# A cross-attention and mixture-of-experts kernel: x and the query weights in one transfer, and three changes of order

## The chip, the cores and the metric

The kernel runs on one core of one Trainium2 chip, in one launch. The metric is the device time of the execution in microseconds (us). The core has five engines with instruction streams of their own: PE (TensorE, with PEld for its weight loads), DVE (VectorE), ACT (ScalarE), POOL (GpSimd) and SP (SyncE, which issues nearly all transfers here). They meet at semaphores that the kernel's text names.

## The reference

All is float32. There are 8 items of 56 tokens with 256 features, for each item a context of 1500 rows, and 8 experts with 512 hidden features.

```python
x = x + _L0_xattn_ref(_layernorm(x), mask, ctx, ctx, wq, wk, wv, wo)
#   q, k_new, v_new = x @ wq.T, x @ wk.T, x @ wv.T
#   k = concat([ctx, k_new]); v = concat([ctx, v_new])
#   out = softmax(q @ k.T / 16) @ v @ wo.T
x = x + _L0_ffn_ref(_layernorm(x), router_w, gate_w, up_w, down_w)
#   probs = softmax(x @ router_w.T); w = probs kept up to a sum of 0.9, sorted by size
#   out = sum over e of ((silu(x @ gate_w[e].T) * (x @ up_w[e].T)) @ down_w[e].T) * w[:, e]
```

The mask is all false and isn't used.

## The kernel before

Tokens are worked on in four pairs of items (`PAIRS`, 112 tokens each), 448 tokens (`TOK`) in all; `EARLY` is the first half of them (pairs 0 and 1), `LATE` the second.

The head. POOL makes constants. PE runs `WARM` matmuls of 128x128 on the constant `average` (L874), which compute nothing that is used. SP issues `wq` (L302), `x` into `x0` (L303) and then the context. PE waits for `wq_in`, takes the mean of the query weights' columns (`query_weight_mean`, L884) so that the layer norm's mean can be left out of the projection, DVE subtracts it (L635), PE waits for `x_in`, transposes the raw tokens (`tokens_transposed`, L866 and L880), ACT copies them (L436), and PE projects the queries (L893). DVE computes the layer norm beside it; its scale comes into the softmax later.

The attention. For each pair, PE computes the scores against the context held by columns (`ring`, L1098), then the new keys (L1119), DVE and ACT do the softmax, PE transposes the probabilities (L866, L1143) and multiplies them with the context held by rows (`rows`, L1070) one pair later. The context comes twice, by columns in 3 parts for each item (`load_columns(b, part)`, 3 buffers, so item b from 3 on waits for the scores of an earlier pair, L312) and by rows in 3 parts (`load_rows(b, part)`, 4 buffers, from item 4 on waiting for `pv_ps`, L318). The scores of a pair start with part 0 of both its items.

The experts. Weights come as 3 MB for each expert (`load_first` for expert 0 in three pieces, `load_expert` for the others). ACT and DVE split each into two parts (`split_hi`, L430, into `whi`; `split_lo`, L682, into `wlo`), and each product is three passes on PE: hi x hi, lo x hi, hi x lo (`expert_in`, L964). A step s is one chunk of 128 hidden features of one expert: `gate(s)`, `up(s)`, ACT's silu (L503), DVE's product (`gated`, L781), the weighting by the router (`weighted`, L794 and L797, with `wbs`), hidden hi and lo (`hidden_hi` L510, `hidden_lo` L803), and `down(s)` (L1000). The first 8 steps are half steps: expert 0 for the early tokens (s = 0 to 3) and for the late ones (4 to 7), so that the experts can start before the attention of the last two pairs is done. Full steps follow from s = 8.

The router. Its weights of a token are made by DVE (`router_weights`, which ends in `w16` and `rw8`, L676). `router_rows(g)` transposes them on PE for the early (g = 0) or late (g = 1) tokens, ACT copies them to `w16T` and `w32T` (L515, L518), `weight_rows(e, ...)` (L1033) spreads an expert's row over all partitions into `wb_ps`, and ACT copies that to `wbs[e]` (L522). Experts 2 to 7 get theirs by a broadcasting transfer.

Order. Nothing plans it: every engine runs its list as the text has it, and SP issues in its own order, standing at a wait with everything behind it. The order of PE in the late chain is written out in L1156 to L1216, that of ACT in L524 to L576, that of DVE in L807 to L855, that of the loads in L342 to L387. Banks that matter: `score_col[0..2]` for half steps, in turn; `ob` and `mb` for the two `router_rows`; `tail` for the late tokens' transposes and for `wb_ps`; `gate(s)` of a half step waits for `sw_done` of step s-3, `gate(8)` for that of step 5, and `up(8)` for `wb_ready` 1.

Of the kernel before, what the change touches and what calls it, by code (L numbers as in the profile page):

```python
# [21 lines left out]
F32 = mybir.dt.float32  # L22
# [6 lines left out]
P = 128  # L29
B, SQ, D = 8, 56, 256  # L30
# [3 lines left out]
PAIRS = B // 2  # L34
KD = D // P
CH = 12
CP = KV // CH
SB = 3
# [4 lines left out]
PT = 2 * SQ  # L43
# [16 lines left out]
MASKED = -3.0e38  # L60
WARM = 10
AVERAGE_STEPS, IDENT_STEPS, CONSTS = 1, 3, 12
USED = HALF + SQ


def build(nc, x, wproj, rw, ctx_t, ctx_n, wffn, out):
    with ExitStack() as ctx:
        def sb(name, shape, dt=F32):
            return ctx.enter_context(nc.sbuf_tensor(name, shape, dt))
# [4 lines left out]
        def sem(name):  # L74
            return ctx.enter_context(nc.semaphore(name))
# [40 lines left out]
        with nc.sbuf_tensor("first", [P, WCOLS], F32) as first:  # L116
# [4 lines left out]
                      for i in range(2)]  # L121
        x0 = sb("x0", [P, PAIRS, D])
        x1 = x0
# [4 lines left out]
        vn = sb("vn", [P, PAIRS, D])  # L128
        with nc.sbuf_tensor("wq", [P, KD, D], F32) as wq:
            pass  # L130
        wo_hi = sb("wo_hi", [P, KD, D], F32R)
# [3 lines left out]
        wkv = sb("wkv", [P, 2, KD, D])  # L135
# [52 lines left out]

        x_in, wq_in, wp_in, wo_in, rw_in = sem("x_in"), sem("wq_in"), sem("wp_in"), sem("wo_in"), sem("rw_in")
        rws_ready = sem("rws_ready")  # L190
# [109 lines left out]
        def _(sp):  # L300

            sp.dma_start(wq[:, :, :], wproj[:, 0]).then_inc(wq_in, 16)  # L302
            sp.dma_start(x0[:, :, :], x).then_inc(x_in, 16)  # L303

# [21 lines left out]
            def load_first(piece):  # L326

                c = (slice(0, 2 * CCOLS), slice(2 * CCOLS, 3 * CCOLS), slice(3 * CCOLS, WCOLS))[piece]
                sp.dma_start(first[:, c], wffn[0][:, c]).then_inc(first_in[piece], 16)
# [15 lines left out]

            sp.dma_start(wkv[:, :, :, :], wproj[:, 1:3]).then_inc(wp_in, 16)
            for part in range(SB):
# [4 lines left out]
            for part in range(SB):  # L352
                load_columns(3, part)
            sp.dma_start(wo[:, :, :], wproj[:, 3]).then_inc(wo_in, 16)
            sp.dma_start(rws[:, :, :], rw).then_inc(rw_in, 16)
# [6 lines left out]
            for part in range(SB):  # L362
                for b in (2, 3):
                    load_rows(b, part)
            for b in (6, 7):
                for part in range(SB):
                    load_columns(b, part)
            for part in range(SB):
                for b in (4, 5):
                    load_rows(b, part)  # L370
            load_first(0)
            for part in range(SB):
                for b in (6, 7):
                    load_rows(b, part)
            load_first(1)
            load_first(2)
# [206 lines left out]
        def _(dve):  # L583
# [47 lines left out]

            dve.wait_ge(wq_in, 16)
            dve.wait_ge(wq_mean_ps, 1)
            mean = wq_mean.rearrange("p (a d) -> p a d", a=1).broadcast_to([P, KD, D])
            dve.tensor_tensor(wq[:, :, :], wq[:, :, :], mean, ALU.subtract).then_inc(wq_ready, 1)  # L635
            dve.wait_ge(x_in, 16)
            layernorm(x0, 0, PAIRS, xn_ready)
# [224 lines left out]
        def _(pe):  # L862
# [70 lines left out]

            pe.wait_ge(wq_in, 16)
            query_weight_mean()
            pe.wait_ge(x_in, 16)
            tokens_transposed(0)
# [49 lines left out]
            def gate_up(s):  # L987
                gate(s)
                up(s)
# [174 lines left out]
            attention_transposed(PAIRS - 1)  # L1164
            up(0)
            output_projection(3)
            router_rows(0)
            gate_up(1)
# [21 lines left out]
            down(2)  # L1190
            down(3)
            pe.wait_ge(rmax_ready, 3)
            router_rows(1)
            gate_up(7)
            pe.wait_ge(w16T_ready, 2)
            weight_rows(0, wb_ps[:, LATE], LATE)
            gate_up(8)
            pe.wait_ge(wb_ready, 2)
# [53 lines left out]
```

## Time and profile before

| | us |
|---|---|
| median of 3 runs (lowest to highest) | 204.45 (204.41 to 204.56) |
| the profiled execution | 204.11 |
| its span | 202.3 |
| PE busy | 197.0 (97%) |
| DVE, ACT busy | 135.6 (67%), 91.5 (45%) |
| DMA from HBM | 39.03 MB, mean 195 GB/s |

The page cuts the span in 40 slices of 5.06 us:

```profile
PE   8999999999999999999999999999999999999993
DVE  0675553347548897976868787878778787876643
ACT  2333635305305576575543635445363545544250
PEclk9999999999999999999999999999999999999999
DMA  4999999999999999400989494591799500000003
```

A digit is the busy share in tenths. The transfers fill slices 2 to 16: in that time the context and the first experts come at about 410 GB/s. PE is busy in all slices but the last. Busy PE is not PE at its peak, as the ends of matmuls are modelled. A matmul in float32 is written as two records, each of them two passes; a start-to-start distance tells more than a duration, since a duration has the pipeline's depth in it.

### The profile page before, as it was taken

How to read it: one execution, taken by the hardware profiler on the slowest of the kernel's cores; microseconds unless marked ns; L12 is line 12 of the kernel's file. 1: busy time of each engine (PE TensorE's matmuls, PEld its weight loads, DVE VectorE, ACT ScalarE, POOL GpSimd, SP SyncE). 2: the span in 40 equal slices, each digit the busy share in tenths (PEclk: the TensorE clock that was granted, in tenths of full speed). 3: DMA queues.
4: the chain of work that ended last, by engine and by line, in shares of the span. 5: the costliest groups of instructions: out<-in, count | busy, mean ns of one | idle time of the engine just before them, and what ended most of it. 6: DMA issues, size and time to landing. Idle time of an engine off the chain costs nothing.

```text
span 202.3 us, 3393 instructions
## 1 busy us (share of the span) xinstructions
PE 197.0 (97%) x1219; PEld 162.4 (80%) x1219; DVE 135.6 (67%) x311; ACT 91.5 (45%) x189; POOL 5.0 (2%) x16
## 2 busy tenths in 40 slices
PE   8999999999999999999999999999999999999993
PEld 8846746646555768998999999999999999999993
DVE  0675553347548897976868787878778787876643
ACT  2333635305305576575543635445363545544250
POOL 7200000000000000000000000000000000000000
PEclk9999999999999999999999999999999999999999
DMA  4999999999999999400989494591799500000003
GB/s 150 410 412 411 407 402 408 407 408 407 408 413 408 408 415 418 202 2 1 29 198 168 101 247 20 174 175 11 235 120 28 22 5 0 0 0 0 3 0 91
DMA packets 11456, 41.09 MB, mean 203 GB/s; under 512 B 1392, under 2 KB 2608, under 8 KB 11440
## 3 DMA queue, kind: packets, MB, share of 16 engines
q1 hardware_dynamic: 11312, 40.76, 65.1%
q8 instruction: 10, 0.16, 0.3%
q10 hardware_dynamic: 128, 0.11, 0.2%
q14 instruction: 6, 0.05, 0.1%
HBM read 39.03 MB, written 0.46 MB: 195 GB/s over the span
## 4 chain that ended last, share of the span: by engine, by line
PE 92%; ACT 3%; DVE 2%; issue 1%; POOL 0%; POOLq 0%
PE scores L964 29%; PE ptb L1000 17%; PE ob L1070 10%; PE scores L1098 10%; PE ob L964 8%; PE ptb L866 2%; PE tail L874 2%; PE mb L1058 2%; PE scores L866 1%; PE tail L1119 1%; PE ob L1081 1%; PE ptb L927 1%; ACT probs L482 1%; PE ptb L893 1%; DVE rows L859 1%; PE ob L917 1%
## 5 line engine op out<-in xcount | busy, mean ns | idle before, releaser
L510 ACT CAST hhi<-rows 128x448 fp32r<-128x448 f32 (+1 forms) x33 | 18.2, 555 | 50.9 <-DVE rows L797 46.6
L803 DVE TENSOR_TENSOR hlo<-rows,hhi 128x448 fp32r<-128x448 f32 (+1 forms) x33 | 20.1, 611 | 19.4 <-ACT hhi L510 19.1
L964 PE MATMUL scores<-x2hi,whi 128*128 128x448 f32 (+1 forms) x116 | 30.5, 344 | 0.1
L964 PE MATMUL scores<-x2lo,whi 128*128 128x448 f32 (+1 forms) x116 | 29.9, 339 | 0.0
L964 PE MATMUL scores<-x2hi,wlo 128*128 128x448 f32 (+1 forms) x116 | 29.7, 337 | 0.0
L682 DVE TENSOR_TENSOR wlo<-ring,whi 128x768 fp32r<-128x768 f32 x28 | 26.8, 957 | 2.5
L1000 PE MATMUL ptb<-hhi,wlo 128*128 128x448 f32 (+1 forms) x68 | 23.3, 342 | 0.0
L430 ACT CAST whi<-ring 128x768 fp32r<-128x768 f32 x28 | 23.3, 831 | 0.0
L1000 PE MATMUL ptb<-hlo,whi 128*128 128x448 f32 (+1 forms) x68 | 23.2, 341 | 0.0
L1000 PE MATMUL ptb<-hhi,whi 128*128 128x448 f32 (+1 forms) x68 | 23.2, 341 | 0.0
L964 PEld LDWEIGHTS scores<-x2hi,whi 128*128 128x128 f32 x116 | 20.3, 188 | 2.2 <-issue 0.9
L1070 PE MATMUL ob<-rows,probsT 125*56 125x256 f32 x192 | 21.7, 380 | 0.0
L964 PEld LDWEIGHTS scores<-x2lo,whi 128*128 128x128 f32 x116 | 20.6, 189 | 1.1
L964 PEld LDWEIGHTS scores<-x2hi,wlo 128*128 128x128 f32 x116 | 20.6, 189 | 1.0
L1098 PE MATMUL scores<-ring,qT 128*64 128x500 f32 x96 | 21.2, 587 | 0.0
L503 ACT ACTIVATE rows<-scores 128x448 f32<-128x448 f32 (+1 forms) x36 | 17.9, 498 | 4.5 <-PE scores L964 4.3
L1070 PEld LDWEIGHTS ob<-rows,probsT 125*56 125x56 f32 x192 | 12.8, 130 | 7.2 <-issue 0.3
L797 DVE TENSOR_TENSOR rows<-rows 128x448 f32<-128x448 f32 (+1 forms) x29 | 17.6, 608 | 0.9
L1098 PEld LDWEIGHTS scores<-ring,qT 128*64 128x64 f32 x96 | 6.4, 137 | 11.2 <-issue 10.8
L482 ACT ACTIVATE probs<-scores,nm,sq 128x500 f32<-128x500 f32 x12 | 9.1, 765 | 13.3 <-DVE nm L750 13.3
L720 DVE TENSOR_REDUCE mx<-scores 128x1 f32<-128x500 f32 x12 | 8.1, 679 | 10.1 <-PE scores L1098 10.1
L781 DVE TENSOR_TENSOR rows<-rows,scores 128x448 f32<-128x448 f32 (+1 forms) x22 | 11.5, 531 | 4.4 <-PE scores L964 2.9
(219 smaller groups left out, 266.6 us busy)
## 6 DMA issues: line engine op xcount, KB each, us to landing
rows<-ctx_n SPq DMA_DIRECT2D x24, 512.0 KB, 13.1
ring<-ctx_t SPq DMA_DIRECT2D x24, 500.0 KB, 9.1
ring<-wffn SPq DMA_DIRECT2D x14, 768.0 KB, 8.9
rows<-w32T SPq DMA_DIRECT2D x6, 224.0 KB, 11.3
first<-wffn SPq DMA_DIRECT2D x1, 768.0 KB, 16.3
first<-wffn SPq DMA_DIRECT2D x2, 384.0 KB, 15.8
x<-xp SPq DMA_DIRECT2D x1, 512.0 KB, 5.1
wkv<-wproj SPq DMA_DIRECT2D x1, 512.0 KB, 10.3
```

The source lines that it names most:

```text
L430: act.copy(whi[u // IC % 2][:, chunk_cols(u)], packed(u)).then_inc(whi_done, 1)
L482: act.activation(probs[:, j * SC:(j + 1) * SC], score_bank(j), ACT.Exp, bias=nm[:, n:n + 1], scale=sq[:, n:n + 1], accum_out=rs[:, 4 * n + ...
L503: act.activation(sil[s % 2][:, STEPS[s][1]], gate_bank(s), ACT.Silu).then_inc(silu_done, 1)
L510: act.copy(hhi[b % 2][:, t], hid[b % 2][:, t]).then_inc(hhi_done, 1)
L682: dve.tensor_tensor(wlo[u // IC % 2][:, chunk_cols(u)], packed(u), whi[u // IC % 2][:, chunk_cols(u)].bitcast(F32), ALU.subtract).then_inc ...
L781: dve.tensor_tensor(sw_of(s), sil[s % 2][:, t], up_bank(s), ALU.mult).then_inc(sw_done, 1)
L797: dve.tensor_tensor(hid[b % 2][:, t], sw_of(s)[:, t], wbs[e][:, t], ALU.mult).then_inc(hid_done, 1)
L803: dve.tensor_tensor(hlo[b % 2][:, t], hid[b % 2][:, t], hhi[b % 2][:, t].bitcast(F32), ALU.subtract).then_inc(hlo_done, 1)
L964: ins = mm(dst, w[k], xx[:, k, t], start=n == 0, stop=n == 3 * KD - 1)
L1000: ins = mm(y_ps[m][:, t], w[m], h[b % 2][:, c], start=s == 0 and i == 0, stop=s == LAST - 2 and i == 2, skip_group_check=True)
L1070: mm(ob[h * HALF:h * HALF + SQ, 0:D], probsT[0:CP, c * PT + h * SQ:c * PT + (h + 1) * SQ], rows[(2 * o + h) % NSLOTS][0:CP, c * D:(c + 1) ...
L1098: ins = mm(scores[h * HALF:(h + 1) * HALF, j * BANK:j * BANK + SC], qT[:, k, n * PT + h * SQ:n * PT + h * SQ + HALF], ring[(2 * n + h) % T ...
```

## The change

`x` and the query weights are laid side by side by the host in one tensor `xw` of 128 rows of 6 x 256 values, 6,144 bytes each, and come as one transfer into one tile `front`, of which `x0` and `wq` are views. One semaphore `front_in` takes the place of `x_in` and `wq_in`; PE and DVE wait for it where they waited for `wq_in`. `wproj` holds the other three projections. Nine warm-up matmuls instead of ten.

Three changes of order: the columns of items 6 and 7 are issued part by part instead of item by item; the first piece of expert 0's weights is issued behind part 0 of the rows of items 6 and 7 instead of ahead of them; in PE's late chain `router_rows(0)` comes ahead of `output_projection(3)`, and `router_rows(1)` and `weight_rows(0, LATE)` come one gate later than before, between the gate and the up of steps 7 and 8.

```diff
--- before.py
+++ after.py
@@ -58,12 +58,12 @@
 EPS = 1e-5
 TOP_P = 0.9
 MASKED = -3.0e38
-WARM = 10
+WARM = 9
 AVERAGE_STEPS, IDENT_STEPS, CONSTS = 1, 3, 12
 USED = HALF + SQ
 
 
-def build(nc, x, wproj, rw, ctx_t, ctx_n, wffn, out):
+def build(nc, xw, wproj, rw, ctx_t, ctx_n, wffn, out):
     with ExitStack() as ctx:
         def sb(name, shape, dt=F32):
             return ctx.enter_context(nc.sbuf_tensor(name, shape, dt))
@@ -119,15 +119,14 @@
         xhi, xlo = [w.rearrange("p (k t) -> p k t", k=KD) for w in (whi[1][:, 0:KD * TOK], whi[1][:, KD * TOK:2 * KD * TOK])]
         kvhi, kvlo = [wlo[1][:, i * 2 * KD * D:(i + 1) * 2 * KD * D].rearrange("p (w k d) -> p w k d", w=2, k=KD)
                       for i in range(2)]
-        x0 = sb("x0", [P, PAIRS, D])
+        front = sb("front", [P, (PAIRS + KD) * D])
+        x0, wq = [front[:, lo * D:hi * D].rearrange("p (n d) -> p n d", d=D) for lo, hi in ((0, PAIRS), (PAIRS, PAIRS + KD))]
         x1 = x0
         xn = sb("xn", [P, PAIRS, D])
         xnT = sb("xnT", [P, KD, TOK])
         qT = sb("qT", [P, KD, TOK + HALF - SQ])
         kT = sb("kT", [P, KD, TOK])
         vn = sb("vn", [P, PAIRS, D])
-        with nc.sbuf_tensor("wq", [P, KD, D], F32) as wq:
-            pass
         wo_hi = sb("wo_hi", [P, KD, D], F32R)
         with nc.sbuf_tensor("wo", [P, KD, D], F32) as wo:
             pass
@@ -186,7 +185,7 @@
         idle = sb("idle", [P, 1])
 
 
-        x_in, wq_in, wp_in, wo_in, rw_in = sem("x_in"), sem("wq_in"), sem("wp_in"), sem("wo_in"), sem("rw_in")
+        front_in, wp_in, wo_in, rw_in = sem("front_in"), sem("wp_in"), sem("wo_in"), sem("rw_in")
         rws_ready = sem("rws_ready")
         first_in = [sem(f"first_in_{piece}") for piece in range(3)]
         wo_hi_ready, wo_lo_ready, oT_lo_ready = sem("wo_hi_ready"), sem("wo_lo_ready"), sem("oT_lo_ready")
@@ -299,8 +298,7 @@
         @block.sync
         def _(sp):
 
-            sp.dma_start(wq[:, :, :], wproj[:, 0]).then_inc(wq_in, 16)
-            sp.dma_start(x0[:, :, :], x).then_inc(x_in, 16)
+            sp.dma_start(front[:, :], xw).then_inc(front_in, 16)
 
             def load_ring(item, src, part):
                 c = ring_parts(item)[part]
@@ -343,7 +341,7 @@
                 for b in (0, 1):
                     load_columns(b, part)
 
-            sp.dma_start(wkv[:, :, :, :], wproj[:, 1:3]).then_inc(wp_in, 16)
+            sp.dma_start(wkv[:, :, :, :], wproj[:, 0:2]).then_inc(wp_in, 16)
             for part in range(SB):
                 load_columns(2, part)
             load_rows(0, 0)
@@ -351,7 +349,7 @@
             load_rows(0, 1)
             for part in range(SB):
                 load_columns(3, part)
-            sp.dma_start(wo[:, :, :], wproj[:, 3]).then_inc(wo_in, 16)
+            sp.dma_start(wo[:, :, :], wproj[:, 2]).then_inc(wo_in, 16)
             sp.dma_start(rws[:, :, :], rw).then_inc(rw_in, 16)
             for b, part in ((1, 1), (0, 2), (1, 2)):
                 load_rows(b, part)
@@ -362,16 +360,17 @@
             for part in range(SB):
                 for b in (2, 3):
                     load_rows(b, part)
-            for b in (6, 7):
-                for part in range(SB):
+            for part in range(SB):
+                for b in (6, 7):
                     load_columns(b, part)
             for part in range(SB):
                 for b in (4, 5):
                     load_rows(b, part)
-            load_first(0)
             for part in range(SB):
                 for b in (6, 7):
                     load_rows(b, part)
+                if part == 0:
+                    load_first(0)
             load_first(1)
             load_first(2)
             load_expert(1, 0)
@@ -629,11 +628,10 @@
                 aggregate(lo, hi)
                 normalize(src, lo, hi, ready)
 
-            dve.wait_ge(wq_in, 16)
+            dve.wait_ge(front_in, 16)
             dve.wait_ge(wq_mean_ps, 1)
             mean = wq_mean.rearrange("p (a d) -> p a d", a=1).broadcast_to([P, KD, D])
             dve.tensor_tensor(wq[:, :, :], wq[:, :, :], mean, ALU.subtract).then_inc(wq_ready, 1)
-            dve.wait_ge(x_in, 16)
             layernorm(x0, 0, PAIRS, xn_ready)
 
             def router_max(r):
@@ -931,9 +929,8 @@
                     ins.then_inc(v_ps, 1)
 
 
-            pe.wait_ge(wq_in, 16)
+            pe.wait_ge(front_in, 16)
             query_weight_mean()
-            pe.wait_ge(x_in, 16)
             tokens_transposed(0)
             tokens_transposed(1)
             pe.wait_ge(wq_ready, 1)
@@ -1163,8 +1160,8 @@
             gate(0)
             attention_transposed(PAIRS - 1)
             up(0)
+            router_rows(0)
             output_projection(3)
-            router_rows(0)
             gate_up(1)
             pe.wait_ge(w16T_ready, 1)
             pe.wait_ge(w32T_ready, 1)
@@ -1189,12 +1186,14 @@
             gate_up(6)
             down(2)
             down(3)
+            gate(7)
             pe.wait_ge(rmax_ready, 3)
             router_rows(1)
-            gate_up(7)
+            up(7)
+            gate(8)
             pe.wait_ge(w16T_ready, 2)
             weight_rows(0, wb_ps[:, LATE], LATE)
-            gate_up(8)
+            up(8)
             pe.wait_ge(wb_ready, 2)
             weight_rows(1, wb_ps, ALL)
             gate_up(9)
@@ -1224,10 +1223,12 @@
 
     x = np.asarray(x)
     ctx = np.asarray(ctx_2048)
-    xp = np.zeros((P, PAIRS, D), x.dtype)
-    xp[:PT] = x.reshape(PAIRS, PT, D).transpose(1, 0, 2)
-    proj = np.stack([np.asarray(w).T.reshape(KD, P, D).transpose(1, 0, 2)
-                     for w in (L0_xattn_wq, L0_xattn_wk, L0_xattn_wv, L0_xattn_wo)], axis=1)
+    wq, *others = [np.asarray(w).T.reshape(KD, P, D).transpose(1, 0, 2)
+                   for w in (L0_xattn_wq, L0_xattn_wk, L0_xattn_wv, L0_xattn_wo)]
+    xw = np.zeros((P, PAIRS + KD, D), x.dtype)
+    xw[:PT, :PAIRS] = x.reshape(PAIRS, PT, D).transpose(1, 0, 2)
+    xw[:, PAIRS:] = wq
+    proj = np.stack(others, axis=1)
     router = np.asarray(L0_ffn_router_w).T.reshape(KD, P, E).transpose(1, 0, 2)
     ctx_t = ctx.reshape(B, CP, SB, GC, KD, P).transpose(0, 5, 2, 4, 3, 1).reshape(B, P, KD * KV)
     ctx_n = np.zeros((B, P, CH * D), ctx.dtype)
@@ -1240,7 +1241,7 @@
     down = np.asarray(L0_ffn_down_w).reshape(E, D, IC, P).transpose(0, 3, 2, 1)
     wffn = np.concatenate([by_chunk(L0_ffn_gate_w), by_chunk(L0_ffn_up_w), down], axis=3).reshape(E, P, WCOLS)
 
-    arrays = {"xp": xp, "wproj": proj, "router": router,
+    arrays = {"xw": xw.reshape(P, (PAIRS + KD) * D), "wproj": proj, "router": router,
               "ctx_t": ctx_t, "ctx_n": ctx_n, "wffn": wffn}
     arrays = {k: np.ascontiguousarray(v) for k, v in arrays.items()}
     nc = bacc.Bacc("TRN2", target_bir_lowering=False, num_devices=1)
```

## Rows read from the trace of the kernel before

**Rows 1.** The page, part 1: busy us (share of the span) x instructions

```profile
PE 197.0 (97%) x1219; PEld 162.4 (80%) x1219; DVE 135.6 (67%) x311; ACT 91.5 (45%) x189; POOL 5.0 (2%) x16
```

**Rows 2.** Waits of TensorE, whole span: us in total, times, longest us

```profile
PE mb L1058 <- DVE oT_lo L706: 0.3, 1, 0.3
PE mb L866 <- DVE w L676: 0.2, 1, 0.2
PE ob L893 <- ACT rows L436: 0.2, 1, 0.2
```

**Rows 3.** Timeline of TensorE, head: start us, us, line, operation, records

```profile
4.99 0.63 PE L874 MATMUL tail<-average 128*128 128x128 f32 x2
...
5.42 1.22 PE L884 MATMUL mb<-wq,average 128*128 128x256 f32 x4
...
5.83 0.81 PE L884 MATMUL mb<-wq,average 128*128 128x256 f32 x3
```

**Rows 4.** DMA issues: tile<-tensor, KB each, median us from issue to landing

```profile
x<-xp SPq DMA_DIRECT2D x1, 512.0 KB, 5.1
...
wq<-wproj SPq DMA_DIRECT2D x1, 256.0 KB, 4.3
```

**Rows 5.** Timeline of SP's queue, head

```profile
0.74 0.40 SPq L302 DMA_DIRECT2D wq<-wproj  x1
1.20 0.41 SPq L303 DMA_DIRECT2D x<-xp  x1
```

**Rows 6.** Stretches: busy us of each engine, granted clock, DMA share, GB/s

```profile
2.00:4.00 2.00, 2.00 (x12) 2.00 (x11) 0.00 (x0) 0.02 (x1) 1.59 (x6) 1.00 0.55 169
...
114.80:116.80 2.00, 2.00 (x11) 1.87 (x11) 1.27 (x2) 1.74 (x3) 0.00 (x0) 1.00 0.83 289
```

**Rows 7.** Line L307, loads of 768 KB issued at 113.7 and at 127.8

```profile
DMA to landing us min/median/max: 4.3/4.3/4.3
...
DMA to landing us min/median/max: 4.5/4.5/4.5
```

**Rows 8.** Timeline of TensorE from up(0) to gate_up(1)

```profile
76.27 0.38 PE L964 MATMUL scores<-x2lo,whi 128*128 128x224 f32 x2
76.94 0.46 PE L1058 MATMUL mb<-wo_hi,oT_hi 128*112 128x256 f32 x2 [0.28 <-DVE oT_lo L706]
...
77.71 0.36 PE L866 MATMUL ob<-ident,w 112*16 112x112 f32 x2
...
78.03 0.35 PE L964 MATMUL scores<-x2hi,whi 128*128 128x224 f32 x1
```

**Rows 9.** Timelines of DVE and of TensorE at the late tokens

```profile
80.96 0.74 DVE L622 TENSOR_SCALAR xn<-x,mv,nr 112x256 f32<-112x256 f32 x2
...
81.93 0.55 PE L866 MATMUL tail<-ident,xn 112*128 112x112 f32 x4
```

**Rows 10.** Timeline of TensorE around router_rows(1)

```profile
90.79 0.27 PE L1000 MATMUL ptb<-hhi,wlo 128*128 128x224 f32 x1
91.30 0.35 PE L866 MATMUL mb<-ident,w 112*16 112x112 f32 x2 [0.24 <-DVE w L676]
...
91.61 0.46 PE L964 MATMUL scores<-x2hi,whi 128*128 128x224 f32 x2
...
93.12 0.36 PE L1033 MATMUL tail<-w16T,sel 16*128 16x224 f32 x1
```

**Rows 11.** Line L307, columns issued from 35.29 (first line) and from 44.11 (second)

```profile
DMA to landing us min/median/max: 13.6/14.3/15.1
...
DMA to landing us min/median/max: 8.5/9.4/10.1
```

**Rows 12.** The chain that ended last, in order of time: start us, us, what

```profile
53.11 5.18 PE scores L1098 x24
```

**Rows 13.** Line L320, rows of items 6 and 7, issued 51.15 to 56.27

```profile
DMA to landing us min/median/max: 14.8/15.7/16.1
```

**Rows 14.** Timeline of ACT, first split of an expert's weights

```profile
68.17 1.59 ACT L430 CAST whi<-first 128x768 fp32r<-128x768 f32 x2
```

## Prediction

> **What bounds the kernel now.** I read the share of busy time first: TensorE (PE) is busy 197.0 of 202.3 us [rows 1], DVE 67%, ACT 45%. A transfer or another engine matters only where it makes PE wait or where the end hangs on it. The list of PE's waits is short: besides the first constant 0.3 us for `oT_lo`, 0.2 for the router weights `w`, 0.2 for ACT's copy of transposed tokens [rows 2]. No wait for a transfer is among them. So an edit can win only what PE loses at these stops, plus what the head before the first real matmul holds.
>
> The head: PE runs the ten warm-up matmuls (L874) until the query weights are there. They are 20 records, 0.22 us apart; the last two start at 4.99 and 5.21, and the mean of the weights (L884) follows at 5.42 with no idle between [rows 3]. The clock has to be read from durations here, since the column of the granted clock shows 1.00 from the start [rows 6]: a mean record of 256 columns costs 0.41 (5.42 to 5.83), the three behind it 0.22 each up to 6.48 [rows 3]. That is the 1.2 GHz level and then the 2.4 GHz level, and the engine had worked without a gap since 0.99 when it rose. `wq` landed at 0.74 + 4.3 = 5.04, `x` at 1.20 + 5.1 = 6.30 [rows 4, 5]; the transposes of `x` start at 6.48, right behind the mean. So both arrivals are covered, `wq` by the warm-up and `x` by the mean, with 0.1 to 0.2 us to spare.
>
> **One transfer for x and wq, nine warm-ups.** The bytes stay the same: 786,432. One issue goes away, and as two issues stand 0.46 us apart [rows 5], every later one of the first stretch is 0.46 earlier. The mean now waits for all the bytes. When have they landed? Three loads of the very same shape (128 rows of 6,144 bytes, from SP, on an idle queue) stand in the trace, issued at 113.67, 127.76 and 141.83; they land 4.3, 4.5 and 4.5 us later [rows 7] (the third row is like the second). Bounds: by `wq`, a third of the bytes, not before 5.04; by `x`, the last byte of the same sum, 6.30 [rows 4, 5]. I take the equal shape: 0.74 + 4.3 to 4.5 is 5.04 to 5.24, say 5.15. How busy the DMA engines are agrees: in 2 to 4 us 0.55 of their time for 169 GB/s, in the two us after the first packet of the mid-kernel load 0.83 for 289 [rows 6]. Starting up loses time in both places, and with fewer, larger packets it loses less.
>
> PE is through nine warm-ups at 4.99. A landing at 5.15 lets it start near 5.25, and a start from standstill costs about 0.1 more at the low clock, since no weight load has run ahead behind the matmul before. So the mean starts in effect at 5.35 against 5.42. Of time won before 5.83 only half counts if the clock rises where it did, because the work that moves there would have run at the high level. Gain 0.05; bounds: free at 4.99 with no start cost gives 0.43 / 2 = 0.21, a landing at 5.3 costs 0.1. From there DVE's subtraction, ACT's copies and the projections follow at fixed distances, so the shift is carried on whole.
>
> One rule of the Trainium skill speaks for more. "DMA: Bandwidth & Descriptors", section "Anatomy of one DMA — SWDGE (gpsimd) path", fits a transfer as about 2.0 us plus bytes / 436e3. By that, an estimate, the front takes 2.0 + 1.8 = 3.8 us and lands at 4.54. The trace disagrees for `wq`: 4.3 measured, 2.6 by the fit.
>
> **router_rows(0) ahead of output_projection(3).** The last pair of `up(0)` starts at 76.27; pairs stand 0.22 apart, so PE can issue again at 76.49, while the projection waits for `oT_lo` until 76.94 [rows 8]. The small transposes cost 77.71 to 78.03, 0.32 us [rows 8], and their input is long there (74.3). They fit into the 0.45, the projection still starts at 76.94, and `gate_up(1)` behind it starts 0.32 earlier. What is late next: the transposes of tokens 2 and 3 wait for `xn`, and its chain (residual, statistics, the steps of the inverse root on DVE) begins at the projection, which doesn't move. `xn` ends at 80.96 + 0.74 = 81.70, PE started at 81.93 [rows 9]. After a release by DVE, PE takes 0.14 at the other stops, with two waits in front perhaps 0.2. So PE, now there at 81.61, starts between 81.84 and 81.93: of the 0.32 there remain 0 to 0.09, and the rest becomes a new idle of some 0.25. I take 0.05.
>
> **router_rows(1) behind gate(7), weight_rows(0) behind gate(8).** PE's last matmul before the stop starts at 90.79; these stand 0.11 apart, so it is free at 90.90, and `router_rows(1)` starts at 91.30 when DVE's `w` is there [rows 10]. `gate(7)` is half of 91.61 to 93.12, 0.75 us [rows 10]; it needs only the bank that gating of step 4 freed at 85.7. It fills the gap, and by its end `w` is some 0.4 old. That removes 0.40. Moving `weight_rows` wins nothing itself. New behind them: ACT's `w16T` copy comes 0.3 later, and `gate(8)`, 1.2 us at full width, covers it; ACT's copy of the weights (94.21 now) comes near 94.2 again, since `weight_rows` moves to 93.9 but ACT has its split behind it already; DVE waits for that copy as today. `gate(8)` at 92.6 needs a gating that ends at 91.4; `down(4)` is at 98.9 and its `hlo` ended at 96.6. Without these covers each would be a stop of PE of the same length as the lateness. Gain 0.40; bounds 0.24, the idle alone, and 0.45.
>
> **Order of the loads.** With the queue full, the transfers of 500 KB land 1.27 us apart. Columns (6, part) are issued from 35.29 and land 13.6 to 15.1 us later, at 48.89 to 51.34; (7, part) wait for the ninth scores, are issued from 44.11 and land at 52.61, 53.88 and 55.07 [rows 11]. Now (7,0) stands second, and (6,1) and (6,2) wait behind it on SP until 44.11. At that time 4.8 us of transfers are still under way (48.89 - 44.11) and five issues take 2.4 us, so the stream stays fed: (7,0) lands at 50.1, (6,1) and (7,1) by 52.6, the last at 55.07. PE wants the parts at 53.11 [rows 12], 54.84 and 56.56: the least spare grows from 0.5 to 1.5. Rows of 4 and 5 are issued 1 us later with 7 us queued ahead: no change at landing. Rows (6,0) and (7,0), today landing at 65.95 and 67.22 [rows 13], come 1.9 earlier, because `first(0)` is behind them; PE wants them at 67.66. `first(0)` lands at 67.2 instead of 64.66, and ACT wants it at 68.17 [rows 14]. All this costs and wins nothing, because nobody waited. If the stream did run dry before 48.8, PE would stand at 53.11 for what is missing. The tightest spare left is rows (7,2), 72.37 [rows 13] against 72.6.
>
> **Sum.** 0.05 + 0.05 + 0.40 = 0.50 us. The profiled execution takes 204.11 (span 202.30 and 1.81 around it), so 203.61 there. It lies 0.34 below the median of the runs, 204.45, so 203.95 for the median. A measurement of this kernel can tell about 0.2% from no change, 0.41 us: the limits are 204.04 and 204.86. This case's own range, from the terms' bounds: 203.7 to 204.3.
>
> **The rivals.**
> - The head gives more. If the front lands before 4.99, PE is never idle, and 0.21 counts instead of 0.05: 203.8, and 203.65 with the other terms at their good ends. Against it: three equal loads at 4.3 or more, and `wq` alone at 4.3 [rows 4, 7]. The Trainium skill's fit above is for it.
> - The late chain gives back what it takes: the idle at 90.9 returns as a wait for ACT or DVE in front of `up(8)` or `gate_up(9)`, where ACT has copy, silu, split and weights in a closer row. 0.1 remains: 204.35. Against it: spares of 1.2 us (gating for `gate(8)`) and 2.3 (`hlo`).
> - The front lands late, slower than before. Today's 256 packets bring their last byte at 6.30 though the engines are busy only 0.55 in 2 to 4 us [rows 6]. If that loss goes by time and not by packets, the front lands between 0.74 + 5.1 = 5.84 and 6.30, PE starts up to 0.98 later than 5.42, and the time is 204.45 + 0.98 - 0.45 = 205.0 (205.6 if three more mean records run at the low level, 0.2 each). It makes the change slower than before from a landing at about 5.8. Against it: the same shape mid-kernel.
> - The new idle of 0.2 to 0.3 us behind the warm-up delays the rise of the clock. If it came only after the transposes, three mean records and eight transposes (5.83 to 7.26) would take twice as long: +1.43, 205.4. For it: the trace shows the rise only after unbroken work. In "TensorE: Matmul & The Clock Gate", Part 1, the Trainium skill calls the throttled clock the default that activity releases; whether so short a break matters, no row here shows.
>
> **How the numbers follow.** Likeliest case 50%, the head gives more 18%, given back 15%, late landing 11%, late clock 6%. Faster by over 0.2%: seven tenths of the first, whose middle is only 0.09 below the limit, all of the second, 2 in 100 from the others: 0.55. Slower: late landing but for its mildest part, and late clock: 0.16. Within: 0.29. Range 203.55 to 204.7: 2 in 100 below it, the two slow cases, 16 in 100, above it.
>
> **What would show it.** Landing of `front` 4.3 to 4.5 us after issue; PE idle about 0.2 before L884, with one or two long records; the stop before L1058 gone, a new one of about 0.25 before the transposes into `tail`; the stop for `w` L676 gone and none new up to 105 us; still no transfer among PE's waits. I am wrong if the front lands before 5.0 or after 5.4, if records of the transposes run at the low level, or if PE stops between `gate(8)` and `down(4)`.

## Result and profile after

The changed kernel takes 203.53 us (median, 203.31 to 203.69), the kernel before on the same chip 204.50 (204.35 to 205.02). The ratio is 0.9947, 95% interval 0.9934 to 0.9960: 1.0 us faster, where 0.50 was forecast, and just below the range (203.55). A second comparison on another occasion gave 203.52 and 0.9962 (0.9949 to 0.9975).

The profiled executions alone would have told another story: 204.11 before and 203.69 after, spans 202.3 and 201.9, a difference of 0.42. So 0.5 us of the gain is not in the pair of traces that one compares first. That is the main thing to explain.

The page after the change, parts 1 and 2 (the lines that answer to [rows 1] and to the table of slices):

```profile
PE 196.8 (98%) x1217; PEld 161.9 (80%) x1217; DVE 135.4 (67%) x311; ACT 91.5 (45%) x189; POOL 5.1 (3%) x16
PE   8999999999999999999999999999999999999993
DVE  0675553347448897976967787878778687876543
DMA  6999999999999999400889594592799600000003
```

Shares and slices are the same to within a digit, except that the transfers' first slice has 6 in place of 4. The waits of TensorE:

```profile
PE ob L891 <- ACT rows L435: 0.2, 1, 0.2
PE scores L961 <- issue: 0.2, 1, 0.2
```

Beside the first constant, of [rows 2] the waits for `oT_lo` and `w` are gone, ACT's copy stays with 0.2, and 0.20 in front of `gate(4)` is on the list now (there was about 0.15 at that place before, too little for the list). The head, as the timeline of TensorE (start us, us, line, operation, records) has it:

```profile
5.34 1.31 PE L882 MATMUL mb<-front,average 128*128 128x256 f32 x4
6.49 0.55 PE L864 MATMUL ptb<-ident,front 112*128 112x112 f32 x4
...
7.62 0.99 PE L891 MATMUL ob<-rows,front 128*128 128x224 f32 x4 [0.20 <-ACT rows L435]
```

and the DMA issues (KB, median us to landing) and the stretch from 2 to 4 us (busy us of PE, PEld, DVE, ACT, POOL, then granted clock, DMA share, GB/s):

```profile
front<-xw SPq DMA_DIRECT2D x1, 768.0 KB, 4.5
```

```profile
2.00:4.00 2.00, 2.00 (x12) 2.00 (x11) 0.00 (x0) 0.03 (x1) 1.59 (x6) 1.00 0.93 361
```

The engines move 361 GB/s where they moved 169 [rows 6]. `front` lands at 0.74 + 4.5 = 5.24, inside the 5.04 to 5.24 taken from [rows 7]. In this execution the transposes start at 6.49, where they started at 6.48 before, and the projection at 7.62 against 7.61: between these two traces the head won nothing. The late chain (timeline of TensorE):

```profile
76.50 0.36 PE L864 MATMUL ob<-ident,w 112*16 112x112 f32 x2
...
76.95 0.46 PE L1055 MATMUL mb<-wo_hi,oT_hi 128*112 128x256 f32 x2
...
77.72 0.38 PE L961 MATMUL scores<-x2hi,whi 128*128 128x224 f32 x2
...
81.76 0.60 PE L864 MATMUL tail<-ident,xn 112*128 112x112 f32 x4
...
83.24 0.46 PE L961 MATMUL scores<-x2hi,whi 128*128 128x224 f32 x2 [0.20 <-issue]
...
85.36 0.35 PE L997 MATMUL ptb<-hhi,whi 128*128 128x224 f32 x1
...
90.80 0.39 PE L961 MATMUL scores<-x2hi,whi 128*128 128x224 f32 x2
...
91.47 0.35 PE L864 MATMUL mb<-ident,w 112*16 112x112 f32 x2
...
104.75 0.56 PE L961 MATMUL scores<-x2hi,whi 128*128 128x448 f32 x2
```

`router_rows(0)` fits in front of the projection, which stays at 76.95 (76.94 in [rows 8]); `gate_up(1)` starts at 77.72 instead of 78.03. At the transposes into `tail` 0.17 of this is left (81.76 against 81.93, [rows 9]), at `down(0)` 0.11 (85.36 against 85.47). `gate(7)` starts at 90.80 where PE was free at 90.90 and then stood until 91.30 [rows 10]. The first full step's gate behind `down(8)` starts at 104.75 instead of 105.24: 0.49, and from there both traces run in step to the end.

The columns of items 6 and 7, five of which now go out behind the wait at 44.1 (line L305):

```profile
DMA to landing us min/median/max: 5.3/7.0/8.3
```

They land at 49.4 to 54.4, with PE in need of them from 53.12 on. The stream did not run dry.

### The profile page after: what moved, and what is told of

The parts are those of the page before. It is cut to its first block, busy times and chain, and to the rows that moved or that the text cites. A ratio compares the mean times of both kernels' runs of the same rounds, so it can differ in the third digit from the quotient of the medians.

```text
span 201.9 us, 3388 instructions
## 1 busy us (share of the span) xinstructions
PE 196.8 (98%) x1217; PEld 161.9 (80%) x1217; DVE 135.4 (67%) x311; ACT 91.5 (45%) x189; POOL 5.1 (3%) x16
## 4 chain that ended last, share of the span: by engine, by line
PE 93%; DMA 2%; ACT 1%; DVE 1%; issue 1%; DVEq 0%
PE scores L961 30%; PE ptb L997 18%; PE ob L1067 10%; PE scores L1095 10%; PE ob L961 8%; PE ptb L864 2%; DMA front<-xw 2%; PE mb L1055 2%; PE scores L864 1%; PE tail L1116 1%; PE ob L1078 1%; PE ptb L925 1%; ACT probs L481 1%; PE ptb L891 1%; DVE rows L857 1%; PE ob L915 1%
```

## Experiments

All ratios are against the kernel before on the same chip, with 95% intervals.

**The parts one by one.** First the head alone (e1: `front`, nine warm-ups, the three old orders):

```diff
-            sp.dma_start(wq[:, :, :], wproj[:, 0]).then_inc(wq_in, 16)
-            sp.dma_start(x0[:, :, :], x).then_inc(x_in, 16)
+            sp.dma_start(front[:, :], xw).then_inc(front_in, 16)
```

> The front transfer and nine warm-ups, none of the three changes of order. The profiled executions showed the first real matmul work at the same time before and after (queries' projection at 7.61 and 7.62), but the medians differ by 0.97 us and the profiled executions by 0.42. Theory H (the missing 0.5 us is in the head, in executions whose two small transfers land later than in the profiled one): ratio 0.9976, about 0.5 us faster than the kernel before. Rival L (it is in the order of the loads): no difference, ratio 1.000. Rival N (it is scatter of the kernel before between executions): no difference, 1.000. In the trace: front lands 4.5 us after issue, PE idle 0.1 to 0.4 before the mean, no wait of PE for a transfer after that.

204.04 us, 0.9979 (0.9969 to 0.9989). The head gives 0.45. The two moves of the late chain alone (e2):

```diff
             up(0)
+            router_rows(0)
             output_projection(3)
-            router_rows(0)
...
+            gate(7)
             pe.wait_ge(rmax_ready, 3)
             router_rows(1)
-            gate_up(7)
+            up(7)
+            gate(8)
             pe.wait_ge(w16T_ready, 2)
             weight_rows(0, wb_ps[:, LATE], LATE)
-            gate_up(8)
+            up(8)
```

> Only the changes of order in PE's late chain (router_rows(0) ahead of output_projection(3), router_rows(1) behind gate(7), weight_rows behind gate(8)); head and loads as before. All theories: 0.45 to 0.5 us faster, ratio 0.9978, as the traces show 0.07 us won at gate(4) and 0.49 at the first full step. If H and L both fall and the chain alone gives 0.9 us (ratio 0.9955), the extra is in the chain's interplay with loads that the profiled execution doesn't show.

204.02 us, 0.9978 (0.9969 to 0.9987): 0.47. The orders of the loads alone (e3):

```diff
-            for b in (6, 7):
-                for part in range(SB):
+            for part in range(SB):
+                for b in (6, 7):
                     load_columns(b, part)
...
-            load_first(0)
             for part in range(SB):
                 for b in (6, 7):
                     load_rows(b, part)
+                if part == 0:
+                    load_first(0)
```

> Only the changes of order among the loads (columns of items 6 and 7 part by part, first piece of expert 0 behind part 0 of the rows of 6 and 7); head and late chain as before. Theory L (in most executions the stream runs a little later than in the profiled one, and the spares of 0.5, 0.44 and 0.2 us at columns (7,0), rows (7,0) and rows (7,2) are not there, so PE waits): 0.5 us faster, ratio 0.9976. H and N: ratio 1.000.

204.49 us, 1.0003 (0.9994 to 1.0012): nothing. And the changed kernel again beside them (e0, no edit):

> The whole change once more, on the chip of the three single parts, to see whether the parts add up. If the earlier result holds: ratio 0.995, 1.0 us faster. Rival N (the earlier runs of the kernel before were scattered high): 0.45 to 0.5 us faster, ratio 0.9977.

203.52 us (203.39 to 204.26; two of its eight executions took 204.25 and 204.26, and no trace shows why). 0.45 + 0.47 + 0 is 0.92, the whole gives 0.97 here: the parts add up. The missing 0.5 us is the head's (theory H), not the loads' (L), and it is not scatter (N).

The traces of e2 and e3 have the head of the kernel before, in other executions, and show it. Timeline of TensorE and DMA issues of e2, then of e3:

```profile
5.65 1.75 PE L884 MATMUL mb<-wq,average 128*128 128x256 f32 x4
...
8.36 0.99 PE L893 MATMUL ob<-rows,wq 128*128 128x224 f32 x4 [0.20 <-ACT rows L436]
```

```profile
x<-xp SPq DMA_DIRECT2D x1, 512.0 KB, 5.6
...
wq<-wproj SPq DMA_DIRECT2D x1, 256.0 KB, 4.8
```

```profile
5.70 1.10 PE L885 MATMUL mb<-wq,average 128*128 128x256 f32 x4 [0.63 <-DMA wq<-wproj]
...
8.04 0.99 PE L894 MATMUL ob<-rows,wq 128*128 128x224 f32 x4 [0.20 <-ACT rows L437]
```

```profile
2.00:4.00 2.00, 2.00 (x11) 2.00 (x11) 0.00 (x0) 0.02 (x1) 1.59 (x6) 1.00 0.53 125
```

`x` lands at 1.20 + 5.6 = 6.80, not at 6.30, and `wq` at 5.5, not at 5.04; the projection starts at 8.04 (e3) and 8.36 (e2), not at 7.61. In the traces of e4, e5 and e7, which have the loads of the same head, `x` lands at 6.7, 6.6 and 6.9. The profiled execution of the kernel before was the earliest of six.

In e3, e4 and e7 PE waits 0.5 to 0.7 us for `wq` and then for `x`. In e2 and e5 it goes another way: the mean starts only 0.1 to 0.2 late, but its records run at the low level until about 7 (1.75 us for the four in e2), so the mean still covers `x`. Both ways the projection starts at 7.92 or later.

With `front` the landing is 5.1 to 5.2 in all four traces of after, e0, e1 and e6, and the projection starts at 7.34 (e1), 7.35 (e6), 7.41 (e0) and 7.62 (after). The middle of the six is 8.07, the middle of the four 7.38: 0.7 us, of which the medians show 0.45. The traced executions are not the median ones, and that explains the difference. Behind the start of the projection hardly anything varies: the profiled execution's time less that start is 196.50 to 196.58 in before, e1, e3, e6 and e7, and 196.05 to 196.07 in after, e0 and e2, which have the new late chain. By that, an estimate, the medians of 204.50 and 204.04 (e1) stand for a projection at about 7.96 and 7.48, 0.48 apart. The profiled execution of the kernel before, with 7.61, lay about 0.3 ahead of its usual head: nearly all of the 0.34 that it lay below the median.

**Warm-ups.** e1 with ten (e6), and the kernel before with nine (e7):

```diff
-WARM = 9
+WARM = 10
```

> As e1, but with ten warm-up matmuls. Theory F (the gain of the head is the earlier last byte: 5.2 instead of 6.8): the mean starts at 5.42 instead of 5.3, 0.05 to 0.1 us lost against e1, ratio 0.9982. Rival W (the tenth warm-up in PE's way was the cost): the whole 0.45 us is gone, ratio 1.000.

204.10 us, 0.9973 (0.9961 to 0.9984), like e1. The mean starts at 5.28 in its trace, not at 5.42, as the last warm-ups already ran at the high level.

```diff
-WARM = 10
+WARM = 9
```

> The kernel before with nine warm-up matmuls and nothing else. Theory F: the mean waits for wq (5.0 to 5.5) and the transposes for x (6.3 to 6.8) anyway: no difference, ratio 1.000. Rival W: 0.4 us faster, ratio 0.998. A third outcome, slower by up to 0.5 us, would say that the idle behind the warm-up delays the rise of the clock.

204.52 us, 0.9996 (0.9985 to 1.0007). The tenth warm-up is worth nothing either way; F holds and W falls.

**What makes the last byte early?** Packet size and the number of issues were the two candidates. First e1 with the one transfer cut into packets of 2,048 bytes (e9):

```diff
-            sp.dma_start(front[:, :], xw).then_inc(front_in, 16)
+            sp.dma_start(front.rearrange("p (a c) -> p a c", a=3), xw[:, :, 0:512]).then_inc(front_in, 16)
...
-    arrays = {"xw": xw.reshape(P, (PAIRS + KD) * D), "wproj": proj, "router": router,
+    arrays = {"xw": np.pad(xw.reshape(P, 3, 512), ((0, 0), (0, 0), (0, 64))), "wproj": proj, "router": router,
```

> As e1 (front transfer, nine warm-ups, old orders), but the source has a gap after every 2,048 bytes, so that the one transfer is made of 384 packets of 2,048 bytes. Theory P (the slow stretch from 2 to 4 us goes by the number of packets: 125 GB/s with packets of 2,048 and 4,096, 338 with 6,144): front lands at 6.8 or later, not at 5.2, PE idles 1.5 us or more before the mean, and the time is 1 to 2 us above e1, ratio 1.003 to 1.008. Rival I (the gain comes from one issue in place of two): front lands at 5.2, ratio 0.998 as e1.

205.28 us, 1.0029 (1.0003 to 1.0054), executions from 204.37 to 206.43. The landing fits neither theory:

```profile
front<-xw SPq DMA_DIRECT2D x1, 768.0 KB, 4.9
```

```profile
2.00:4.00 2.00, 2.00 (x12) 2.00 (x11) 0.00 (x0) 0.02 (x1) 1.59 (x6) 1.00 0.74 232
```

```profile
5.79 2.05 PE L881 MATMUL mb<-front,average 128*128 128x256 f32 x4 [0.59 <-DMA front<-xw]
7.63 0.95 PE L863 MATMUL ptb<-ident,front 112*128 112x112 f32 x4
```

384 packets are in at 5.64, 1.2 earlier than the 256 packets of the kernel before in e2. So size costs at most some 0.4 us against `front`, and P falls as the main cause. The median stands between two groups of executions: six took 204.37 to 204.64, six 205.93 to 206.43. The first group is 0.4 above e1, as the landing is. The trace is of the second (206.09), and its last two lines show what made it slow: PE idles 0.59 behind nine warm-ups, and then the mean's four records take 2.05 us and the transposes run at the low level too (see below). Then e1 with two transfers of 64 rows each (e8):

```diff
-            sp.dma_start(front[:, :], xw).then_inc(front_in, 16)
+            for rows_half in (slice(0, HALF), slice(HALF, P)):
+                sp.dma_start(front[rows_half, :], xw[rows_half, :]).then_inc(front_in, 16)
```

> As e1, but the front is issued as two transfers of 64 rows each, with the same 6,144 byte packets (128 in all). Theory P: lands within 0.3 us of e1's 5.2, as the second issue stands 0.46 us later but the packets are as few; ratio 0.998 to 0.999. Rival I: two issues bring back the old landing, 6.3 to 6.8 as x had, ratio 1.000 or above.

206.08 us, 1.0064 (1.0041 to 1.0087). The second half lands at 6.57, as theory I had it, but not by I's mechanism:

```profile
2.00:4.00 2.00, 2.00 (x12) 2.00 (x11) 0.00 (x0) 0.02 (x1) 1.59 (x6) 1.00 0.98 246
```

The engines are busy all the time (0.98) and still move only 246 GB/s, against 0.93 and 361 for the one transfer of 128 rows. The transfers of 64 rows each were slower in themselves here, so this run does not tell I from P.

The third candidate is the place in memory. In the kernel before, `wq` is the first quarter of `wproj`'s rows: a piece of 2,048 bytes every 8,192. The change packs it anew, and that can be had without the single transfer, in the kernel before (e10):

```diff
-            sp.dma_start(wq[:, :, :], wproj[:, 0]).then_inc(wq_in, 16)
+            sp.dma_start(wq[:, :, :], wqx).then_inc(wq_in, 16)
...
-    arrays = {"xp": xp, "wproj": proj, "router": router,
+    arrays = {"xp": xp, "wqx": proj[:, 0], "wproj": proj, "router": router,
```

> The kernel before, with the query weights in a tensor of their own (rows of 2,048 bytes next to each other) instead of as the first quarter of rows of 8,192 bytes; still two transfers, 2,048 and 4,096 byte packets. Theory S (what slows the start is how wq lies in memory, one piece of 2,048 bytes every 8,192): wq lands near 4.9 and x near 5.6 instead of 5.5 and 6.8, DMA rate in 2 to 4 us well above 125 GB/s, ratio 0.998. Rival I (two issues) and rival P (256 packets): nothing changes, x at 6.3 to 6.9, ratio 1.000.

203.94 us, 0.9981 (0.9968 to 0.9994).

```profile
x<-xp SPq DMA_DIRECT2D x1, 512.0 KB, 3.7
...
wq<-wqx SPq DMA_DIRECT2D x1, 256.0 KB, 2.7
```

```profile
2.00:4.00 2.00, 2.00 (x12) 2.00 (x11) 0.00 (x0) 0.03 (x1) 1.58 (x6) 1.00 0.99 314
```

`wq` lands at 3.44 and `x` at 4.90, with two issues and the packets of before; the rate from 2 to 4 us is 314 GB/s against 121 to 169 in the kernels that read `wq` from `wproj`. The same from the other side, e1 with two transfers out of `xw` (e11):

```diff
-            sp.dma_start(front[:, :], xw).then_inc(front_in, 16)
+            sp.dma_start(front[:, PAIRS * D:], xw[:, PAIRS * D:]).then_inc(front_in, 16)
+            sp.dma_start(front[:, 0:PAIRS * D], xw[:, 0:PAIRS * D]).then_inc(x_in, 16)
```

> As e1, but the one tensor xw is fetched by two transfers, first its last 2,048 bytes of each row (wq), then its first 4,096 (x), each with its own semaphore, so packets and issues are those of the kernel before and only the place in memory is that of e1. S: x lands near 5.6, ratio 0.998 to 0.999. I and P: x lands at 6.3 to 6.9 as before, ratio 1.000 with the idle before the mean of 0.1 to 0.6 us.

203.93 us, 0.9978 (0.9965 to 0.9990); wq's columns land at 3.54, x's at 4.79. S holds. Here 2,048 byte pieces every 6,144 bytes cost nothing, so the fault is not simply a gap between pieces; whether it is the 8,192 or something else about `wproj`'s place was not tried and stays open. The single transfer that the change is named for is 0.4 us slower to land than two (5.2 against 4.8), and its larger packets are not the main thing that helped.

**The late chain's two moves apart.** The second alone (e4):

```diff
+            gate(7)
             pe.wait_ge(rmax_ready, 3)
             router_rows(1)
-            gate_up(7)
+            up(7)
+            gate(8)
...
-            gate_up(8)
+            up(8)
```

> The kernel before with router_rows(1) behind gate(7) and weight_rows(0) behind gate(8) alone. By the terms of the sum: 0.40 us faster, ratio 0.9980; the stop before the transposes of the router weights is gone. Rival: the chain's 0.47 us needs both moves, and this alone gives 0.24 or less, ratio 0.9988 or above.

204.07 us against 204.45, 0.9984 (0.9975 to 0.9992): 0.38 by the medians, 0.33 by the ratio. The stop for `w` is gone from the list of waits. The first alone (e5):

```diff
-            output_projection(3)
             router_rows(0)
+            output_projection(3)
```

> The kernel before with router_rows(0) ahead of output_projection(3) alone. By the terms of the sum: 0.05 us faster (0 to 0.09), ratio 0.9998; of 0.32 us won before the projection the rest is a new wait of about 0.25 us before the transposes into tail. Rival: the whole 0.32 stays, ratio 0.9984.

204.25 us, 0.9993 (0.9984 to 1.0002): 0.2 by the medians, 0.14 by the ratio, not clear of nothing. The trace can tell more, if the head's scatter is taken out by counting from the start of the output projection (timeline of TensorE):

```profile
77.59 0.46 PE L1058 MATMUL mb<-wo_hi,oT_hi 128*112 128x256 f32 x2
...
82.41 0.60 PE L866 MATMUL tail<-ident,xn 112*128 112x112 f32 x4
```

The transposes into `tail` start 4.82 behind it, 4.82 and 4.81 in e2 and in the changed kernel, and 4.99, 5.00 and 4.99 in the kernel before, e3 and e4, which have the old order. So 0.17 of the 0.32 is there at the transposes, and 0.12 behind them: `gate_up` starts 0.37 after the transposes now and 0.32 before (81.93 to 82.25), as PE starts them from standstill. The first matmul of `down(8)`, 104.02 in the kernel before, stands 27.08 behind the projection there and in e3, 26.95 in e5, 26.69 in e4, 26.57 in e2 and 26.58 after. That is 0.13 for the first move, 0.39 for the second and 0.51 for both.

**Why bytes 0.4 us earlier don't show in the median, and the clock.** In e10 all is there at 4.90, and yet:

```profile
5.42 1.91 PE L884 MATMUL mb<-wq,average 128*128 128x256 f32 x4
7.13 0.59 PE L866 MATMUL ptb<-ident,x 112*128 112x112 f32 x4
```

The mean starts right behind the ten warm-ups and then takes 1.91 us for its four records (in [rows 3] one took 0.41 and three 0.22): the clock rose only near 7.1. In the trace of e12 (below) it rose within the warm-ups:

```profile
3.71 1.09 PE L874 MATMUL tail<-average 128*128 128x128 f32 x6
```

Six warm-up records start at 3.71 and the mean follows at 4.64; at the 0.21 apart of the low level it would be 5.00, and from 4.31 on they stand 0.11 apart. With no break in PE's work the rise is thus seen at about 4.1 (e11), 4.2 (e12), 5.8 (before) and 7.1 (e10): it moves between executions by 3 us. The trace of e10 is its slowest execution of twelve (204.83, projection at 8.30), that of e11 its fastest of twelve (203.21, projection at 6.56), though their bytes land within 0.1 us of each other. The 1.6 us between them lie in the head, and the clock's level is what differs there.

The next kernels have the two transfers of e11 with all orders of the changed kernel (e12, nine warm-ups), and then fewer warm-ups:

> The changed kernel, but xw fetched by two transfers (wq's columns first, then x's), each with its semaphore; nine warm-ups. If the parts add up (0.47 for the late chain, 0.52 for this head): 203.5, ratio 0.9955, like the changed kernel. The mean starts at 4.99 at the earliest, x lands at 4.8.

203.42 us (202.75 to 204.08), 0.9959 (0.9943 to 0.9974): as forecast. In the trace, the fastest of the six, the mean starts at 4.64, earlier than 4.99, by the early rise of the clock.

```diff
-WARM = 9
+WARM = 8
```

> As e12 with eight warm-ups: the mean can start at 4.54. W: a third of the way to e13, 0.2 us faster than e12, ratio 0.9945. K: as e12.

203.25 us (202.76 to 203.32), 0.9933 (0.9921 to 0.9945).

```diff
-WARM = 9
+WARM = 6
```

> As e12 with six warm-ups, so the mean can start at 3.65 (0.99 + 6 x 0.443), just behind wq at 3.5; at the low clock its four records end at 5.3, behind x at 4.8, so PE has no idle. Theory W (the warm-ups stand in the way): 1.33 us less work at the low clock, of which half or more counts: 0.5 to 1.0 us faster than e12, 202.5 to 203.0, ratio 0.991 to 0.993. Rival K (the moment of the clock's rise sets the head, whatever the work before it): the work before the rise is at the low clock anyway, gain 0.66 at most where the rise comes late, and none if less work before it makes it come later: ratio 0.9955 or higher.

203.29 us (202.80 to 203.66), 0.9942 (0.9929 to 0.9955). Fewer warm-ups give 0.17 (eight) and 0.13 (six) below e12 by the medians of five and six executions; all three intervals overlap, so even that is not shown to be a gain. W's 0.5 to 1.0 for six did not come, though the bytes are there. The trace of e13 has the mean at 3.73, but all four records at the low clock, while that of e12 has it at 4.64 at the high one:

```profile
3.73 2.05 PE L884 MATMUL mb<-front,average 128*128 128x256 f32 x4
...
7.05 0.99 PE L893 MATMUL ob<-rows,front 128*128 128x224 f32 x4
```

```profile
4.64 1.03 PE L884 MATMUL mb<-front,average 128*128 128x256 f32 x4
...
6.64 1.00 PE L893 MATMUL ob<-rows,front 128*128 128x224 f32 x4 [0.20 <-ACT rows L436]
```

So in e13 the earlier start was paid at the low level until the clock rose. The spread of the executions is 1.3 us with nine warm-ups (e12), 0.6 with eight and 0.9 with six, of five or six executions each. Last, the six warm-ups in front of the single transfer, the changed kernel otherwise:

```diff
-WARM = 9
+WARM = 6
```

> The changed kernel (one transfer, landing at 5.2) with six warm-ups: PE idles from 3.65 to 5.3. If an idle of 1.6 us before the real work costs the clock nothing, the time is that of the changed kernel, 203.5, ratio 0.9955. If the clock's rise is delayed in part of the executions (as with the idle of 0.6 in e9, where it came at 10.7, and 1.9 in e8, where it fell back from 7.7 to 11.1), the median is 1 to 3 us higher, ratio 1.000 to 1.01, with a wide scatter.

205.00 us (203.46 to 206.13), 1.0015 (0.9991 to 1.0040).

```profile
5.31 2.04 PE L882 MATMUL mb<-front,average 128*128 128x256 f32 x4 [1.38 <-DMA front<-xw]
7.14 0.95 PE L864 MATMUL ptb<-ident,front 112*128 112x112 f32 x4
```

Here PE stands 1.4 us behind six warm-ups. Compared with the changed kernel's 203.5 the median is 1.5 us up and the scatter 2.7 us, while the landing is the same. Three of the twelve executions took 203.46 to 203.56, as if the break cost nothing, and nine 204.65 to 206.13. In the trace (204.65) the mean and the first transposes are at the low level; that this makes the median is an inference from one trace each of e14 and e9, which both show it. A break does not always do it: e7 has one of 0.54 us behind nine warm-ups, nearly that of e9, and its mean runs at the high level but for the start:

```profile
5.75 1.10 PE L884 MATMUL mb<-wq,average 128*128 128x256 f32 x4 [0.54 <-DMA wq<-wproj]
```

In e8 PE stood 1.9 us ahead of the mean, which started at 6.68 at the high level; then the granted clock fell, in the column that the profile has for it (stretches of 1 us, columns as above):

```profile
7.00:8.00 1.00, 1.00 (x7) 0.87 (x6) 0.10 (x1) 0.00 (x0) 0.00 (x0) 0.84 1.07 424
8.00:9.00 1.00, 1.00 (x7) 0.91 (x5) 1.00 (x3) 0.78 (x3) 0.00 (x0) 0.50 0.98 392
...
11.00:12.00 1.00, 1.00 (x6) 0.96 (x5) 0.81 (x5) 0.41 (x2) 0.00 (x0) 0.95 1.06 432
```

It is 0.50 from 8 to 11 us (1.2 GHz), with PE busy throughout, then 0.95. That the break is the cause is not shown by this one trace.

## Why the prediction was wrong, point by point

- **The step that failed: one execution taken for the median's head.** "It lies 0.34 below the median of the runs, so 203.95 for the median" carried the profiled execution's lead as a constant outside the sum. It sat in the head: `wq` at 5.04 and `x` at 6.30 were the earliest of six traces (5.0 to 5.6 and 6.3 to 6.9), so "both arrivals are covered" was true there and not in the usual execution. Of the other five traces PE waits for both in three, and in two the mean covers `x` only because it runs late and at the low level. The term of the head was 0.05 with bounds up to 0.21; it measures 0.45. The bound was too small because it took the covers as given. (The spare of `wq` in [rows 3, 4] was 5.42 - 5.04 = 0.38, not "0.1 to 0.2", which is right for `x` alone; the sum doesn't use it.) With that term the sum is 0.45 + 0.12 + 0.39 = 0.96, and 0.97 was measured. For the profiled execution 203.61 was forecast and 203.69 came: there the head won nothing, and nearly all came from the late chain.
- **Landing of the front: right in number, wrong in reason.** 5.04 to 5.24 forecast, 5.1 to 5.2 measured. That "with fewer, larger packets it loses less" is at most 0.4 us of it (e9), and e10 shows the cause: the loss came from reading `wq` out of `wproj`. Three equal loads were a good measure of the new transfer; what was missing was a measure of the old ones without their fault. Contiguous, `wq` lands 2.7 us after issue. The Trainium skill's fit for transfers that POOL issues ("DMA: Bandwidth & Descriptors", section "Anatomy of one DMA — SWDGE (gpsimd) path", about 2.0 us plus bytes / 436e3) gives 2.6 for it, an estimate, as SP issues here, and for that the trace of e10 agrees. The 1.7 us by which `wq` missed the fit was read as a fault of the fit; it was one of the kernel. For 768 KB the estimate by the fit is 3.8, and the traces show 4.4 to 4.5: there they decide against it.
- **router_rows(0): right in its mechanism, too small.** The projection stayed at its time, and a new idle came in front of the transposes. What is left is 0.12 to 0.13, forecast 0.05 with 0 to 0.09. The term that was mis-sized is "After a release by DVE, PE takes 0.14 at the other stops, with two waits in front perhaps 0.2": in the changed kernel `xn` ends at 80.97 + 0.74 = 81.71 (below) and PE starts at 81.76, 0.05 later.

```profile
80.97 0.74 DVE L621 TENSOR_SCALAR xn<-front,mv,nr 112x256 f32<-112x256 f32 x2
```

- **router_rows(1): right.** 0.40 forecast, 0.39 in the traces, 0.38 by e4's medians. No wait for ACT or DVE took its place.
- **Loads: right.** Cost and gain 0, and the landings of the columns as worked out (50.1 forecast for (7,0), 49.4 measured, as the stream is some 0.7 earlier).
- **The rivals.** The late landing did not happen. The late clock did not show in any trace of the change, whose break is 0.1 to 0.3 us. But the rival is real behind a longer break: e14 and e13 both have six warm-ups, e14 with a break of 1.4 us and 205.00, e13 without one and 203.29. It doesn't come each time (e7), and e13 and e10 show a rise as late as 6.6 and 7.1 without any break. "The head gives more" came true in amount (203.65 at its end) by another way than the one priced, an early landing before 4.99.

## What to carry to other kernels

Before a head or any stretch that hangs on transfers is costed from one trace, look at it in several executions: a trace that is faster than the median has its luck somewhere, and an edit that takes out a usual lateness wins more than a lucky trace shows. A small first load that lands late for its size deserves a look at where its bytes lie: a tensor of its own won here what a new layout of two tensors won. Matmuls that only keep PE going should bridge the time until the data without a gap; one more or less cost nothing that could be measured (e6, e7), a gap of 1.4 us cost 1.5 in the median (e14), though nothing in three executions of twelve.

## What the hardware showed that was not expected

- `wq` as 2,048 byte pieces every 8,192 bytes in `wproj`: 4.3 to 4.9 us to landing and 121 to 169 GB/s from 2 to 4 us; from a tensor of its own 2.7 us and 314 GB/s.
- Two transfers of 64 rows by 6,144 bytes: engines busy 0.98, 246 GB/s; one of 128 rows: 0.93, 361.
- The clock's rise moves between executions, from about 4.1 to 7.1 us with unbroken work, and after breaks of 0.6 and 1.4 us records at the low level are seen past 8 us. The Trainium skill ("TensorE: Matmul & The Clock Gate", Part 1) says that the moment isn't bound to the kernel's start, and the traces agree, though they spread over 3 us where it has ±500 ns from run to run.
- Eight warm-ups, two transfers and the orders of the changed kernel together (e15) took 203.25, 0.3 us less than the changed kernel's 203.53. Their ratios' intervals, 0.9921 to 0.9945 and 0.9934 to 0.9960, overlap, so it is not shown to be faster.
